# Keys of all eight steps turned by VectorE and moved through DRAM, instead of six of eight

### What is the reference?

```python
BATCH, SEQ, HIDDEN = 2, 512, 512
HEADS, HEAD_DIM, BLOCK = 32, 128, 32
qkv = silu(xn @ qkv_w.T)                     # q, k, v of every head
def step(kv, blk):                           # over blocks of 32 tokens
    cq, ck, cv = blk
    scores = einsum('bhnd,bhmd->bhnm', cq, ck) * diag_decay
    intra  = einsum('bhnm,bhmd->bhnd', scores, cv)
    inter  = einsum('bhnd,bhde->bhne', cq * q_decay, kv)
    kv_next = kv * block_decay + einsum('bhnd,bhne->bhde', ck * k_decay, cv)
    return kv_next, intra + inter
...
normed = norm_w * attn * rsqrt(mean(attn * attn) + EPS)
y = x + (sigmoid(xn @ gate_w.T) * normed) @ out_w.T + ffn(xn)
```

### What was edited?

The keys of steps 2 and 6 are turned by VectorE and moved through DRAM as well, and the two transposes of these steps on TensorE are gone. `PLACE` picks which of two DRAM buffers a step uses. SyncE's order takes `move_keys(g, 2)` ahead of the load of G23's weights and `move_keys(g, 6)` ahead of the fade load of the fourth head; VectorE turns the keys of step 2 after the low part of QK1 "p", and those of step 6 after the add of step 4. The fade product of step 1 waits for the stores of step 2, that of step 5 for those of step 6, since they share a buffer. ScalarE's order changes around steps 2 and 5; TensorE does the second product of QK2 ahead of `state(2)`, and the fourth product of QK3 ahead of the third. The diff repeats its edits of the orders for the last group; these copies are left out here.

```diff
@@ -52,8 +52,9 @@
 G_AT = (0, 1, 2, 0, 2, 1, 0, 2)
 G_FREE = (-4, 0, 0, 4, 4, 8, 8, 12)
 
-MOVED = (0, 1, 3, 4, 5, 7)
-TURNED = (2, 6)
+MOVED = (0, 1, 2, 3, 4, 5, 6, 7)
+TURNED = ()
+PLACE = (0, 1, 0, 1, 0, 1, 0, 1)
 
 SLOPES = tuple(2.0 ** (-8.0 / HEADS * (h + 1)) * (1.0 - 1 / (32 - 1 + 1e-5) + 1e-5) for h in range(HEADS))
 
@@ -307,12 +308,12 @@
 
                 sp.wait_ge(blocks_turned, STEPS * g + s + 1)
                 for i in range(D // 32):
-                    sp.dma_start(keys_dram[MOVED.index(s) % 2, :, i, :].rearrange("(j t) n -> t j n", j=4),
+                    sp.dma_start(keys_dram[PLACE[s], :, i, :].rearrange("(j t) n -> t j n", j=4),
                                  k_blocks[32 * i:32 * i + 32, :].rearrange("t (j n) -> t j n", j=4)).then_inc(keys_out[s], 16)
                 sp.wait_ge(keys_out[s], 64 * g + 64)
                 at_least(sp, state_made, STEPS * g + s)
                 for a in range(2):
-                    sp.dma_start(keys_t[:, a, :].rearrange("p (i c) -> p i c", c=32), keys_dram[MOVED.index(s) % 2, :, :, 32 * a:32 * a + 32]).then_inc(keys_in[s], 16)
+                    sp.dma_start(keys_t[:, a, :].rearrange("p (i c) -> p i c", c=32), keys_dram[PLACE[s], :, :, 32 * a:32 * a + 32]).then_inc(keys_in[s], 16)
 
             def load_y(u, b):
 
@@ -358,6 +359,7 @@
                 load_near(4 * g + 1)
                 unit_taken(g, QK1)
                 load_rows(0, 20 * g + 8, 20 * g + 9)
+                move_keys(g, 2)
                 unit_taken(g, QK2)
                 load_rows(1, 20 * g + 13, 20 * g + 17)
                 load_fade(4 * g + 1)
@@ -393,6 +395,7 @@
                     load_rows(1, 20 * g + 23, 20 * g + 27)
                 move_keys(g, 5)
                 load_near(4 * g + 3)
+                move_keys(g, 6)
                 load_fade(4 * g + 3)
                 if final:
                     load_y(0, 0)
@@ -916,13 +919,13 @@
                     copy_m1(QK2)
                     hi(QK1, "r")
                     weight(QK2, 4)
+                    probs(2)
+                    copy_u2(QK2)
                     keys(2)
                     weight(G23, 1)
-                    probs(2)
-                    weight(G23, 3)
-                    copy_u2(QK2)
                     gated_hi(1)
                     state_high(2)
+                    weight(G23, 3)
                     out_weight(0)
                     silu(QK2, "p")
                     weight(G23, 2)
@@ -972,15 +975,15 @@
                     weight(G01, 1)
                     weight(G01, 2)
                     hi(QK3, "p")
+                    silu(QK3, "x")
+                    hi(QK3, "x")
+                    keys(5)
                     probs(5)
-                    keys(5)
+                    silu(QK3, "q")
                     squares(4)
                     state_high(5)
-                    silu(QK3, "x")
-                    hi(QK3, "x")
+                    hi(QK3, "q")
                     gated_hi(4)
-                    silu(QK3, "q")
-                    hi(QK3, "q")
                     silu(QK3, "r")
                     whole(QK3, "r")
                     copy_m1(QK0)
...
@@ -1383,6 +1386,8 @@
                     else:
                         u = UNIT_OF_HEAD[s // 2]
                         dve.wait_ge(silued["qx"[b]], ev(g, u) + 1)
+                    if s in (2, 6):
+                        dve.wait_ge(att_whole, STEPS * g + s - 1)
                     last = MOVED[MOVED.index(s) - 1]
                     if s:
                         dve.wait_ge(keys_out[last], 64 * g + 64)
@@ -1416,7 +1421,7 @@
                     N = STEPS * g + s
                     dve.wait_ge(cross_ready, N + 1)
                     dve.wait_ge(fade_in, 16 * (4 * g + s // 2) + 16)
-                    dve.wait_ge(keys_out[(1, 1, 3, 4, 5, 5, 7, 7)[s]], 64 * g + 64)
+                    dve.wait_ge(keys_out[(1, 2, 3, 4, 5, 6, 7, 7)[s]], 64 * g + 64)
                     dve.tensor_tensor(cross[:], side[:, 0:HALF], fade[:], ALU.mult).then_inc(cross_made, 1)
 
                 def add_cross(s):
@@ -1592,6 +1597,7 @@
                     state_low(1)
                     make_c22(QK1)
                     lo(QK1, "p")
+                    turn_keys(2)
                     lo(QK1, "q")
                     make_c12(QK1)
                     lo(QK1, "x")
@@ -1643,6 +1649,7 @@
                     lo(QK3, "p")
                     fade_cross(4)
                     add_cross(4)
+                    turn_keys(6)
                     probs_lo(5)
                     gate_att(4)
                     make_c12(QK3)
...
@@ -2130,8 +2139,9 @@
                     scores(2)
                     prod(QK2, 6)
                     output(-1)
+                    prod(QK2, 2)
                     state(2)
-                    prod(QK2, 2, 5)
+                    prod(QK2, 5)
                     prod(QK2, 7)
                     inter(2)
                     attend(2)
@@ -2161,7 +2171,7 @@
                     scores(5)
                     inter(4)
                     attend(4)
-                    prod(QK3, 3, 4)
+                    prod(QK3, 4, 3)
                     state(5)
                     prod(QK0, 1)
                     output(6)
...
```

### What did one profiled run look like?

How to read it: one execution, slowest core, us unless ns; L and a number is a source line. 1 busy time by engine, 2 the same in 40 slices (tenths; PEclk the granted TensorE clock), 3 DMA queues, 4 the chain that set the end, 5 groups by cost and what they waited for, 6 DMA issues and landing times.

```text
span 1060.7 us, 20381 instructions
## 1 busy us (share of the span) xinstructions
PE 1052.3 (99%) x6290; PEld 934.5 (88%) x6290; DVE 643.6 (61%) x1196; ACT 679.1 (64%) x1465; POOL 633.7 (60%) x626
## 2 busy tenths in 40 slices
PE   8999999999999999999999999999999999999998
PEld 7998889888898888988899888988889888998897
DVE  6866564656646565564745656465655657456567
ACT  9677565766657566675756666576656757567542
POOL 5557563684737647485554847367463764647745
PEclk9999999999999999999999999999999999999999
DMA  8223222131223212032211312213121322213232
GB/s 297 85 63 90 60 65 60 52 90 41 66 55 80 83 47 77 17 105 57 68 55 57 81 45 62 60 55 84 45 65 50 103 66 64 55 54 91 70 106 81
DMA packets 124579, 77.10 MB, mean 73 GB/s; under 512 B 82784, under 2 KB 104544, under 8 KB 124512
## 3 DMA queue, kind: packets, MB, share of 16 engines
q1 hardware_dynamic: 124224, 75.84, 25.7%
q10 hardware_dynamic: 288, 0.52, 0.1%
HBM read 63.23 MB, written 13.11 MB: 72 GB/s over the span
## 4 chain that ended last, share of the span: by engine, by line
PE 97%; DVE 1%; DMA 1%; POOL 0%; issue 0%; DVEq 0%; SPq 0%; POOLq 0%
PE bank_q L1932 9%; PE bank_q L1933 9%; PE bank_q L1934 9%; PE bank_r L1932 6%; PE bank_p L1932 6%; PE bank_p L1933 6%; PE bank_r L1933 6%; PE bank_p L1934 6%; PE bank_r L1934 6%; PE outp L1932 5%; PE outp L1933 5%; PE outp L1934 5%; PE att L2037 4%; PE side L2018 3%; PE att L2043 3%; PE score L1992 3%
## 5 line engine op out<-in xcount | busy, mean ns | idle before, releaser
L475 POOL TENSOR_TENSOR w_lo<-combo,w_hi 128x768 fp32r<-128x768 f32 (+1 forms) x128 | 164.8, 1295 | 120.0 <-ACT w_hi L671 119.8
L475 POOL TENSOR_TENSOR w_lo<-raw,w_hi 128x256 fp32r<-128x256 f32 (+1 forms) x128 | 131.9, 1033 | 84.6 <-ACT w_hi L671 83.6
L526 POOL TENSOR_TENSOR sum_sq<-sum_sq,square 128x512 f32<-128x512 f32 x64 | 82.9, 1296 | 98.6 <-ACT square L849 98.6
L1500 DVE TENSOR_TENSOR acc<-acc,outp 128x512 f32<-128x512 f32 x116 | 79.2, 683 | 64.8 <-PE outp L1934 64.8
L1932 PE MATMUL bank_q<-c_hi,w_hi 128*128 128x512 f32 x276 | 108.5, 393 | 0.0
L1933 PE MATMUL bank_q<-c_lo,w_hi 128*128 128x512 f32 x276 | 107.8, 391 | 0.0
L1934 PE MATMUL bank_q<-c_hi,w_lo 128*128 128x512 f32 x276 | 107.8, 391 | 0.0
L1932 PE MATMUL outp<-wo_hi,g_hi 128*128 128x512 f32 x250 | 98.0, 392 | 0.0
L1933 PE MATMUL outp<-wo_lo,g_hi 128*128 128x512 f32 x250 | 97.7, 391 | 0.0
L1934 PE MATMUL outp<-wo_hi,g_lo 128*128 128x512 f32 x250 | 97.4, 390 | 0.0
L671 ACT ACTIVATE w_hi<-combo 128x768 fp32r<-128x768 f32 (+1 forms) x128 | 81.0, 634 | 21.2 <-issue 11.7
(11 more groups left out here) (321 smaller groups left out, 3459.2 us busy)
## 6 DMA issues: line engine op xcount, KB each, us to landing
raw<-w_chunks SPq DMA_DIRECT2D x165, 256.0 KB, 3.3
keys_dram<-cross SPq DMA_DIRECT2D x192, 32.0 KB, 1.6
keys_t<-keys_dram SPq DMA_DIRECT2D x96, 64.0 KB, 2.4
near_dram<-near SPq DMA_DIRECT2D x2, 2048.0 KB, 10.0
table<-near_dram SPq DMA_DIRECT2D x32, 128.0 KB, 2.1
fade<-near_dram SPq DMA_DIRECT2D x32, 128.0 KB, 3.1
y<-x SPq DMA_DIRECT2D x8, 256.0 KB, 2.8
out<-acc SPq DMA_DIRECT2D x7, 256.0 KB, 2.2
```

Of the source, the lines that this page charges most:

```text
L475: pool.tensor_tensor(piece(w_lo[i % 2], j), piece_source(i, j), piece(w_hi[i % 2], j).bitcast(F32), ALU.subtract).then_inc(wlo[j], 1)
L526: pool.tensor_tensor(sum_sq[:, s % 2, :], sum_sq[:, s % 2, :], square[:], ALU.add).then_inc(summed, 1)
L1500: dve.tensor_tensor(tile, tile, outp, ALU.add).then_inc(acc_done, 1)
```

### How long did it take before?

| what | value |
|---|---|
| median of 3 runs | 1061.95 us (1061.89 to 1062.09) |
| the profiled execution: its own time / its span | 1062.53 us / 1060.7 us |
| TensorE matmul busy | 1052.3 us (99%) |
| TensorE's share of the chain that ended last | 97% |
| ScalarE, VectorE, GpSimd busy | 679.1, 643.6, 633.7 us (64, 61, 60%) |
| TensorE transposes of keys (L1999) | 32, of 273 ns each |
| granted TensorE clock | 1.0 |

### What happened to the run time?

Slower: a run takes 0.59% more time than it did.

The changed kernel took 1068.78 us (median of four runs, 1068.22 to 1069.36), the kernel before 1062.02 us beside it: a ratio of 1.0059, with a 95% interval of 1.0047 to 1.0071. It is slower by 6.8 us between the medians and by 6.3 us (5.0 to 7.5) by the ratio; the forecast was 1065.5 us.

A forecast was written before the change was run, and what follows sets the result against it. TensorE was taken to bound the kernel. A loss of 0.88 us per group less 0.22 saved gave 0.66, times eight 5.3 us; somewhat less was taken: 1065.5 us, range 1058.0 to 1069.5.

The forecast's parts named there:

- the transposes give back 0.22 us a step: On TensorE, first odd-score matmul to first full score: 0.57 us with the two transposes, 0.35 without; sixteen steps give 3.5 us.
- the fade product slips by 1.73 us: On VectorE, third step: the product waits for the stores to leave the shared buffer, slipping from 455.07 to 456.8.
- TensorE waits 0.4 us at the state of the third step: At `state(2)`, which TensorE reaches at about 462.05, while ScalarE's `keys(2)` slips to about 462.4: a 0.4 us wait.
- GpSimd's first split of G23's weights moves by about 3.5 us: GpSimd's split, behind late-loaded weights and `keys(2)`, moves from 459.27 to about 462.75; the combinations end about 3.5 us later.
- TensorE waits next at the fourth product of QK2, behind the u3 copy: ScalarE's `copy_u3(QK2)` ends at about 467.8, the product had started at 466.97: 0.88 us lost per group net of third step's saving.
- A net loss of 0.66 us in a group, 5.3 us in all: Per group, 0.88 us lost around the third step, 0.22 us kept in the seventh; net 0.66 times eight groups is 5.3.
- I take somewhat less, since slips on ScalarE are partly absorbed: Final adjustment of the sum: less than the 5.3 us loss is taken, giving 1065.5 us.
- The strongest way to faster: ScalarE reaches `keys(2)` and the combinations a microsecond sooner than counted, both waits vanish: 1058.4 us; chance of faster 0.33.

### Why the kernel became slower, and where the prediction was right and wrong

The main cause is the buffer that the turned keys share with the cross product. The keys of the third step, written there just ahead of the second step's fade product, hold that product until four stores have left for DRAM: 1.71 us, eight times. VectorE and ScalarE work in fixed orders, so the add, the square, the mask and the u2 copy slip too, and the fading of the third step's keys behind them; TensorE then stands at the state of the third step for 0.53 us in a group (1.42 us in the first, which has no output of a group before it ahead of that state), and the matmuls of a state that waited take it 0.1 us more. With the keys turned into an idle tile, and only the waits that this needs, the ratio fell from 1.0059 to 1.0009, 5.3 us of the 6.3 us (0.0059 of 1062) by which the change was slower. The buffer does this together with an order that the change made: it put the fading of the third step's keys behind the u2 copy on ScalarE. These keys were back from DRAM by about 462.6 us of the fourth group, 2 us before ScalarE came to fade them. Whether the fading at its old place, with the buffer shared, would have spared TensorE the wait was not run.

A smaller part comes by way of the weights of G23, whose load was put behind the third step's keys and whose first split behind their fading. Issuing the load earlier changed nothing while the buffer was shared (1.0059); with an own buffer it gave 1.6 us, and with the split moved ahead as well 1.2 us more. These two steps are no larger than the intervals of the ratios, but the traces show them: from the state of the second step to that of the fourth, TensorE takes 26.46 us in the fourth group before and 27.31 after the change, 26.68 with the own buffer, 26.55 with the early load as well and 26.38 with the early split as well. The second wait of TensorE, 0.42 us in a group at the state of the fourth step, came for the larger part by this way: its gap went from 0.73 to 0.45 us, where the kernel before had 0.31. What makes the rest was not tried; in the last of these traces ScalarE works without a pause up to its u3 copy, where it idled 1.30 us before the change, so its order is the likely place.

Step by step:

- That the transposes give back 0.22 us a step was right. In the third step the scores follow 0.21 us sooner. With the seventh step changed alone the kernel ran at 0.9983 of before (0.9973 to 0.9992), 1.8 us less (0.8 to 2.9), against eight times 0.22. That the two agree so well is partly chance, as in the last group of that kernel TensorE waited 1.1 us at the state of the sixth step.
- That the fade product slips by 1.73 us, and that TensorE waits 0.4 us at the state of the third step, was right in place and mechanism: 1.71 and 0.53 us, and 0.1 us more for the matmuls that waited, which the forecast did not count.
- That GpSimd's first split of G23's weights moves by about 3.5 us was right. It moved from 459.27 to 465.61, and the writing of the third step's keys from 452.71 to 455.42; against that it came later by 6.34 - 2.71 = 3.6 us.
- That TensorE waits next at the fourth product of QK2, behind the u3 copy, was wrong. I counted four combinations ahead of ScalarE's split, but that split takes only the first three, and it began at 468.47, with the fourth combination only starting. The product followed its predecessor after 0.12 us. The wait came one step later, at the state of the fourth step, 0.42 us beyond the gap of before.
- A net loss of 0.66 us in a group, 5.3 us in all, came out at 0.64: 0.85 lost between the states of the second and the fourth step (26.46 to 27.31 us), 0.21 won between those of the sixth and the seventh (10.23 to 10.02). So close a sum is partly luck: the first wait cost about 0.64 us where 0.4 were forecast, and the second 0.42 us where the forecast had 0.70 (0.88 - 0.40 + 0.22) and the wrong place.
- The step that failed in the sum is "I take somewhat less, since slips on ScalarE are partly absorbed", which made 5.3 us into 3.5. Nothing was given back behind the two waits: from the state of the fourth step to that of the sixth the fourth group took 32.3 us in both kernels. And the first group lost 0.9 us more than the others, which the forecast did not count.
- The strongest way to faster, that both waits vanish and 1058.4 us are left, did not come about. Even with own buffer, early load and early split together the ratio was 0.9983 (0.9974 to 0.9993), no better than with the seventh step changed alone.

The seventh step has the same stores and loads, and no fade product waits for them: its stores leave before the next one is due. It costs TensorE nothing in seven of the eight groups. The Trainium skill, in "VectorE: DVE Perf Modes", section "Rules for kernel authors", advises TensorE for a 128x128 transpose whose destination may be PSUM. For the third step, with the buffer and the orders of this change, the trace agrees: 0.21 us of TensorE against a buffer occupied for 0.45 + 2.94 us, and a wait behind it. For the seventh step the measurement goes against it: with VectorE and DRAM in place of TensorE's transposes there alone, the kernel was 1.8 us faster.

### What carries over to other kernels?

Work taken off the busiest engine pays only if what replaces it fits into the orders of the others: read, for each buffer that the new path occupies, who writes it next and when. Stores out of a shared buffer held it until they had landed (here a wait of 1.71 us), and an engine that works in a fixed order carried that wait into everything behind it. Undo the first wait alone before blaming the next: here an early load was worth nothing until the buffer was free, and 1.6 us after.

### What did the runs show of the hardware?

- Two transposes of 273 ns each in the list cost TensorE 0.21 to 0.22 us together, by the distance from start to start.
- The state's four matmuls took 0.71 us instead of 0.60 where they had waited for the faded keys, and the next matmul came 0.47 us after their start instead of 0.36, so here a wait cost TensorE about 0.1 us more than its gap.
- A store of 32 KB of keys lands after a median of 1.6 us, a load of 64 KB after 2.4 us; with four stores issued in a row (1.75 us), 2.94 us passed from the first issue to the loads that wait for all four.
